# Cross-attention scores: the two heads offset by one maxima product, short key tile first, waits and one copy moved

**Profile.** The page is one execution under the profiler, slowest core; times in us unless marked ns, Lnnn a source line. Parts: engine busy times, 40 slices in busy tenths (PEclk is TensorE's granted clock), DMA queues, the critical chain, the costliest instruction groups (busy, mean ns, idle before and its releaser), DMA issues.

```text
span 2981.7 us, 71611 instructions
## 1 busy us (share of the span) xinstructions
PE 2765.3 (93%) x28248; PEld 2281.2 (77%) x28248; DVE 1956.2 (66%) x3986; ACT 1693.9 (57%) x3422; POOL 2121.2 (71%) x1708
## 2 busy tenths in 40 slices
PE   5699999999999999999999999999999999998371
PEld 3588888888888888888888888888888888886250
DVE  6667767767667667667667667677676677674104
ACT  2366666656656566666566566666565666663020
POOL 2277777777777777787777777777777777786305
PEclk8799999999999999999999999999999999998595
DMA  3100000000000000000000000000000000000032
GB/s 96 46 9 19 8 20 7 20 9 7 20 9 18 9 20 7 20 9 18 9 9 18 9 20 7 20 7 19 9 19 7 18 11 7 9 8 20 23 93 64
DMA packets 89908, 57.79 MB, mean 19 GB/s; under 512 B 14806, under 2 KB 87211, under 8 KB 89586
## 3 DMA queue, kind: packets, MB, share of 16 engines
q1 hardware_dynamic: 87538, 49.42, 5.7%
q0 software_dynamic: 2048, 3.91, 0.5%
HBM read 44.93 MB, written 8.65 MB: 18 GB/s over the span
## 4 chain that ended last, share of the span: by engine, by line
PE 82%; issue 5%; DVE 4%; POOL 3%; DMA 3%; ACT 2%; SPq 1%; POOLq 0%; DVEq 0%; ACTq 0%
PE ps L1343 28%; PE ps L1355 20%; PE ps L1323 7%; PE ps L1312 4%; PE ps L1313 3%; PE ps L1314 3%; PE ps L1296 3%; PE ps L1298 3%; PE ps L1297 3%; PE ps L1364 2%; PE ps L1373 2%; DMA shift_f<-row_shifts 2%; PE ps L1303 2%; DVE rden L1027 1%; PE ps L1460 1%
## 5 line engine op out<-in xcount | busy, mean ns | idle before, releaser
L616 POOL TENSOR_TENSOR key_sums<-key_sums,prob_T 128x512 f32<-128x512 f32 (+1 forms) x1408 | 1807.5, 1284 | 162.7 <-POOL key_sums L616 1.8
L1009 DVE TENSOR_REDUCE mx<-ps 128x1 f32<-128x400 f32 (+1 forms) x2048 | 1065.8, 569 | 209.4 <-PE ps L1323 184.0
L779 ACT ACTIVATE prob_T<-ps 128x512 f32<-128x512 f32 x1536 | 834.1, 596 | 172.9 <-PE ps L1343 155.5
L1355 PE MATMUL ps<-prob_T,v_sb 128*64 128x256 f32 (+1 forms) x6656 | 742.0, 380 | 2.3 <-ACT prob_T L782 2.3
L1355 PEld LDWEIGHTS ps<-prob_T,v_sb 128*64 128x64 f32 (+1 forms) x6656 | 478.7, 137 | 244.2 <-ACT prob_T L782 3.2
L1343 PE MATMUL ps<-shift,shift_w 64*128 64x256 f32 (+1 forms) x3328 | 505.3, 300 | 14.0 <-ACT heads_raw L768 7.5
L612 POOL TENSOR_TENSOR key_sums<-prob_T 128x512 f32<-128x512 f32 x128 | 165.9, 1296 | 451.5 <-ACT prob_T L779 451.5
L994 DVE SCALAR_TENSOR_TENSOR k_lo<-ps,bk_c,k_hi 128x400 fp32r<-128x400 f32 (+1 forms) x512 | 319.7, 635 | 233.2 <-ACT k_hi L736 233.2
L1343 PE MATMUL ps<-q_hi,k_hi 64*128 64x256 f32 (+1 forms) x3328 | 470.8, 279 | 0.0
L1343 PE MATMUL ps<-q_lo,k_hi 64*128 64x256 f32 (+1 forms) x3328 | 469.2, 278 | 0.0
L1343 PE MATMUL ps<-q_hi,k_lo 64*128 64x256 f32 (+1 forms) x3328 | 467.7, 277 | 0.0
(11 more groups left out here) (172 smaller groups left out, 3458.6 us busy)
## 6 DMA issues: line engine op xcount, KB each, us to landing
shift_f<-row_shifts SPq DMA_DIRECT2D x256, 64.0 KB, 2.6
ctx_raw<-in_ctx_dram SPq DMA_DIRECT2D x16, 768.0 KB
row_shifts<-nm_T SPq DMA_DIRECT2D x512, 0.5 KB
tables<-in_L_ffn_W_dram SPq DMA_DIRECT2D x16, 256.0 KB, 3.3
slots_in<-zeros SPq DMA_DIRECT2D x32, 64.0 KB
xs<-in_x_dram SPq DMA_DIRECT2D x8, 256.0 KB, 3.1
xres<-in_x_dram SPq DMA_DIRECT2D x8, 256.0 KB, 2.9
v_sb<-slots_in SPq DMA_DIRECT2D x8, 256.0 KB, 2.7
```

What stands on the lines that cost most here:

```text
L616: op = nc.gpsimd.tensor_tensor(acc[0:rows, :, :], acc[0:rows, :, :], prob_T[0:rows, :, k, :], ALU.add)
L779: nc.scalar.activation(prob_T[:, h, 2 * i:2 * i + 2, :].rearrange("p k t -> p (k t)"), ps[:, bank, :], ACT.Exp).then_inc(ring_act, 1)
L1009: v.tensor_reduce(mx[:, qt, h, c:c + 1], ps[:, at.bank("mx", r, c, qt, h), 0:WID[c]], AX.X, ALU.max).then_inc(ring_dve, 1)
L1355: last = mm(ps[h * DH:h * DH + DH, bank, 0:T], v_sb[0:rows, r % NJ // 2 % 2, k, v0 + h * DH:v0 + h * DH + DH], prob_T[0:rows, h, k, :], st ...
```

**Old kernel.**

- median of 3 runs: 2986.05 us
- profiled execution, its own time: 2983.51 us
- profiled execution, span: 2981.7 us
- TensorE (PE) products busy: 2765.3 us, 93%
- TensorE weight loads (PEld) busy: 2281.2 us, 77%
- GpSimd (POOL) busy: 2121.2 us, 71%
- VectorE (DVE) busy: 1956.2 us, 66%
- ScalarE (ACT) busy: 1693.9 us, 57%

**Task.**

```python
q = (x @ Wq + bq).reshape(b, 256, 16, 64)          # b = 16 sequences, 16 heads of 64
k = (ctx @ Wk + bk).reshape(b, 1601, 16, 64)       # 1601 keys in each sequence
v = (ctx @ Wv + bv).reshape(b, 1601, 16, 64)
scores = einsum('bqhd,bkhd->bhqk', q, k) * 64 ** -0.5
attn = softmax(scores, axis=-1)
y = einsum('bhqk,bkhd->bqhd', attn, v).reshape(b, 256, 1024) @ Wo + bo
```

**Modification.** The short tile (65 keys) becomes unit 0, and units 1 to 6 hold the pairs of full tiles. Within a unit the second head's steps come one product behind the first's: a maxima product of the second head stands where the second head's first step stood, and the maxima product of the first head stands before the second head's last step. Each bank is waited for on its own, where its first product is issued. The waits for the keys and the queries (`kh_ok`, `qh_ok`) at each maxima product are replaced by one wait at the first unit of a slot. The maxima, the exponentials and GpSimd's sums follow the new order, and ScalarE copies the denominators' sums before the shift.

```diff
@@ batch_fills
-            if following:
-                maximum(s + 1, unit)
             if i < UNITS:
-                for h in range(2):
-                    put("act", "s", s, i, h)
+                put("act", "s", s, i, 0)
+            if following:
+                maximum(s + 1, unit, 1)
+            if i < UNITS:
+                put("act", "s", s, i, 1)
+            if following:
+                maximum(s + 1, unit, 0)
@@ GpSimd, sum_keys
-                for k in range(1, KT):
+                for n, k in enumerate([1, KT - 1] + list(range(2, KT - 1))):
@@ ScalarE, exps
-                wait(act, key_sum, at.n(12, s - 1, min(2 * i + 1, 12)))
+                wait(act, key_sum, at.n(12, s - 1, (2, 1)[i] if i < 2 else 2 * i))
@@ ScalarE, batch
-                    if following:
-                        shift_out(at, s + 1)
...
                     if before:
                         sums_out(at, s - 1)
+                    if following:
+                        shift_out(at, s + 1)
@@ VectorE, maxima
-                    for h in range(2):
+                    for h in (1, 0):
@@ TensorE
-            def maximum(at, r, c, qt):
-                pe.wait_ge(kh_ok, at.n(4, r, c + 1))
-                pe.wait_ge(qh_ok, at.n(1, r, 1))
-                banks = banks_of(at, *[("mx", r, c, qt, h) for h in range(2)])
-                for h in range(2):
-                    lanes = slice(h * DH, h * DH + DH)
-                    mm(ps[:, banks[h], 0:WID[c]], ...
+            def maximum(at, r, c, qt, h):
+                bank, = banks_of(at, ("mx", r, c, qt, h), also=[("k", r, 3), ("q", r)] if (c, qt) == (0, 0) else [])
+                lanes = slice(h * DH, h * DH + DH)
+                mm(ps[:, bank, 0:WID[c]], ...
-            def score_unit(at, s, i):
-                banks = banks_of(at, *[("s", s, i, h) for h in range(2)],
-                                 also=[("k", s, 3), ("q", s)] if i == 0 else [])
...
-                    for step in range(4):
-                        for h in range(2):
...
+            def score_unit(at, s, i, unit):
+                tiles = [2 * i - 2, 2 * i - 1] if i else [KT - 1]
+                steps = [(n, k, step) for n, k in enumerate(tiles) for step in range(4)]
+                first, = banks_of(at, ("s", s, i, 0), also=[("k", s, 3), ("q", s)] if i == 0 else [])
+                if i == 0:
+                    pe.wait_ge(shift_ok, at.n(1, s, 1))
+                for at_step, part in enumerate(steps):
+                    ahead = score_step(s, 0, first, *part)
+                    if at_step == 0:
+                        if unit:
+                            maximum(at, s + 1, *unit, 1)
+                        second = bank_of(at, "s", s, i, 1)
+                    else:
+                        score_step(s, 1, second, *steps[at_step - 1])
+                ahead.then_inc(rows_full[0], 1)
+                if unit:
+                    maximum(at, s + 1, *unit, 0)
+                score_step(s, 1, second, *steps[-1]).then_inc(rows_full[1], 1)
```

More of the change, by code:

```diff
@@ L72, in batch_fills, with maximum @@
     put = lambda owner, *key: fills.append((key, owner))
-    def maximum(r, unit):
-        for h in range(2):
-            put("dve", "mx", r, *unit, h)
+    def maximum(r, unit, h):
+        put("dve", "mx", r, *unit, h)
     if kind == "start":
@@ L86, in batch_fills @@
         for unit in MAX_UNITS:
-            maximum(0, unit)
+            maximum(0, unit, 1)
+            maximum(0, unit, 0)
         for c in range(4):
@@ L606, in sum_keys @@
                     wait(pool, ring_full, at.full("den", s - 2))
-                for k in range(1, KT):
+                for n, k in enumerate([1, KT - 1] + list(range(2, KT - 1))):
                     if k % 2 == 0 or k == 1:
-                        _, count = at.freed("s", s, k // 2, 1)
+                        _, count = at.freed("s", s, max(1, (k // 2 + 1) % UNITS), 1)
                         pool.wait_ge(ring_act, count)
@@ L613, in sum_keys @@
                     else:
-                        pool.wait_ge(key_sum, at.n(12, s, k - 1))
+                        pool.wait_ge(key_sum, at.n(12, s, n))
                         rows = KREM if k == KT - 1 else P
@@ L777, in exps @@
                     bank = at.bank("s", s, i, h)
-                    if i < UNITS - 1:
-                        nc.scalar.activation(prob_T[:, h, 2 * i:2 * i + 2, :].rearrange("p k t -> p (k t)"),
+                    if i > 0:
+                        nc.scalar.activation(prob_T[:, h, 2 * i - 2:2 * i, :].rearrange("p k t -> p (k t)"),
                                              ps[:, bank, :], ACT.Exp).then_inc(ring_act, 1)
@@ L1012, in row_shift @@
             def row_shift(at, r, qt):
-                _, count = at.freed("mx", r, 3, qt, 1)
+                _, count = at.freed("mx", r, 3, qt, 0)
                 dve.wait_ge(ring_dve, count)
@@ L1315, in values @@
                 last.then_inc(ring_full, 1)
-            def maximum(at, r, c, qt):
-                pe.wait_ge(kh_ok, at.n(4, r, c + 1))
-                pe.wait_ge(qh_ok, at.n(1, r, 1))
-                banks = banks_of(at, *[("mx", r, c, qt, h) for h in range(2)])
-                for h in range(2):
-                    lanes = slice(h * DH, h * DH + DH)
-                    mm(ps[:, banks[h], 0:WID[c]], q_hi[r % 2][lanes, qt * P:qt * P + P],
-                       k_hi[r % 2][lanes, KEY0[c]:KEY0[c] + WID[c]], start=True, stop=True).then_inc(rows_full[h], 1)
@@ L1326, in score_unit @@
-            def score_unit(at, s, i):
-                banks = banks_of(at, *[("s", s, i, h) for h in range(2)],
-                                 also=[("k", s, 3), ("q", s)] if i == 0 else [])
+            def maximum(at, r, c, qt, h):
+                bank, = banks_of(at, ("mx", r, c, qt, h), also=[("k", r, 3), ("q", r)] if (c, qt) == (0, 0) else [])
+                lanes = slice(h * DH, h * DH + DH)
+                mm(ps[:, bank, 0:WID[c]], q_hi[r % 2][lanes, qt * P:qt * P + P],
+                   k_hi[r % 2][lanes, KEY0[c]:KEY0[c] + WID[c]], start=True, stop=True).then_inc(rows_full[h], 1)
@@ new lines, in score_step @@
+            def score_step(s, h, bank, n, k, step):
+                rows = P if k < KT - 1 else KREM
+                lanes, cols = slice(h * DH, h * DH + DH), slice(k * P, k * P + rows)
+                keys_part = (shift_w[lanes, 0:rows], k_hi[s % 2][lanes, cols], k_hi[s % 2][lanes, cols],
+                             k_lo[s % 2][lanes, cols])[step]
+                query_part = (shift, q_hi[s % 2], q_lo[s % 2], q_hi[s % 2])[step]
+                return mm(ps[0:rows, bank, n * T:n * T + T], keys_part, query_part[lanes, :],
+                          start=(step == 0), stop=(step == 3))
@@ L1331, in score_unit @@
+            def score_unit(at, s, i, unit):
+                tiles = [2 * i - 2, 2 * i - 1] if i else [KT - 1]
+                steps = [(n, k, step) for n, k in enumerate(tiles) for step in range(4)]
+                first, = banks_of(at, ("s", s, i, 0), also=[("k", s, 3), ("q", s)] if i == 0 else [])
                 if i == 0:
                     pe.wait_ge(shift_ok, at.n(1, s, 1))
-                tiles = [k for k in (2 * i, 2 * i + 1) if k < KT]
-                rows = P if i < UNITS - 1 else KREM
@@ L1335, in score_unit @@
-                for n, k in enumerate(tiles):
-                    cols = slice(k * P, k * P + rows)
-                    for step in range(4):
[L1338 to L1346, removed]
+                for at_step, part in enumerate(steps):
[6 more added lines that the diff above has]
+                        score_step(s, 1, second, *steps[at_step - 1])
@@ L1381, in batch @@
                     for i, unit in enumerate(MAX_UNITS):
-                        if following:
-                            maximum(at, s + 1, *unit)
                         if i < UNITS:
-                            score_unit(at, s, i)
+                            score_unit(at, s, i, unit if following else None)
+                        elif following:
+                            maximum(at, s + 1, *unit, 1)
+                            maximum(at, s + 1, *unit, 0)
                     if s == 6 and more:
@@ L1414, in _ @@
             for unit in MAX_UNITS:
-                maximum(at, 0, *unit)
+                maximum(at, 0, *unit, 1)
+                maximum(at, 0, *unit, 0)
             for c in range(4):
```

**Estimate beforehand.** TensorE was taken to bound the slot, in a loop with ScalarE in the score units. The sum was 2986 - 70 (waits) - 5 (issue) + 15 (pairing) = 2926 us, with a range of 2872 to 2976 us.

**Effect.** Run time went down by 2.2%.

The kernel after takes 2921.57 us (median, 2920.9 to 2922.53), against 2987.92 us for the kernel before in the same comparison: a ratio of 0.978, with a 95% interval of 0.977 to 0.980. It is 66 us faster, and the forecast was 2926 us.

The account below looks back on a forecast made before the run.

Parts of the forecast that it names:

- The loop: Score units: every second unit's scores wait for exponentials of two units earlier, 357 times, 73.0 us; the offset breaks this.
- The step that failed: Score units: with the loop broken by the heads' offset, 70 us of the 94.8 us of waits are gained.
- The 94.8 us: TensorE's waits for exponentials: 73.0 us at score products and 21.8 us at the values' first product behind the last unit.
- ScalarE's pace: Score units: four exponentials take 2.22 us, then 0.27 us of waiting; a narrow margin below TensorE's 2.26 us for two units.
- The short tile first and the later shift copy free a few microseconds more: Unit order and ScalarE's copy order: a gain of a few microseconds, with no number in the sum.
- The pairing: Unequal products of two heads side by side, twice a unit: 50 us lost, one chance in three, 15 us in the mean.
- The issue: A slot's first maxima product: its 52.0 us of issue mostly move to the first score product; 5 us counted as gained.
- the first term: Score units: the 70 us counted as gained from the 94.8 us of waits for exponentials.
- the second: Short tile first and later shift copy: a few microseconds more freed, with no number in the sum.

**Why the prediction was right in its number and wrong in its parts.**

The main cause of the 66 us is that TensorE waits less for ScalarE's exponentials in the score stage, which falls from 8.44 to 7.92 us a slot while the other stages stay; the 73.0 us that score products had waited for them, at every second unit, are no longer in the list of waits. Three parts of the change are needed for the whole gain: the heads' offset (without it 2952.4 us instead of 2921.6), the short tile first (without it 2963.8 us) and the denominators copied before the shift (without it 2949.4 us). The losses from undoing one part add up to 101 us, more than the 66 us gained, so no part has a price of its own: with any two of them the kernel is 23 to 37 us faster than before, with the offset alone 7.7 us.

- The loop. The prediction said that every second unit waits because both exponentials of a unit and TensorE's next unit follow each other, and that the offset breaks this. The loop is shown twice: with the heads side by side again, scores wait 252 times for exponentials, and the sixteen score products of such a unit take 1.11 us instead of 0.95 us; with the offset order kept but both banks waited for at the start of a unit, 28 us are lost. The offset frees only the first head of it. In the kernel after, the second head's first weight load still starts 0.05 us behind the exponential that frees its bank (medians, from the fourth of the seven units on), and such units start 1.14 to 1.21 us apart instead of 1.13 us.
- The step that failed is the next one: that the offset by itself turns 70 of the 94.8 us of waits into time. Made alone in the kernel before, it takes the time from 2986.7 to 2979.0 us, 7.7 us. Besides the second head's wait in each unit, the end of the stage took the gain back: the values' first product then needs the bank of the twelfth full exponential, where it needed the eleventh's in the kernel before. The first of the twelve starts 1.3 to 1.4 us into the stage (averages of the two runs that have the offset and the short tile last), they take 6.87 us, and the values' first product starts 0.05 us behind the last of them. Taking a wait out of a loop moved it in part to the loop's end. No run says how much of the 70 us went to each of the two.
- The 94.8 us themselves. The prediction counted 21.8 us of them as the values' first product waiting for an exponential. The trace before does not bear that out: the exponential it needs had ended 0.19 us earlier on average. With the heads side by side and the short tile first it had ended 0.56 us earlier, and the idle time was the same, 21.5 us; in the kernel after 28.7 us stand there. ScalarE's pace was misread as well: the four exponentials in 2.22 us hold idle time that the view joins. Two back to back start 0.49 us apart, so ScalarE alone would need about 1.98 us for two units (an estimate, four times that), and the margin to TensorE's 2.26 us was not narrow.
- "The short tile first and the later shift copy free a few microseconds more" was too small by far. On top of the offset, the later copy (run together with the fewer waits, which are worth nothing in the kernel after) takes the time from 2979.0 to 2963.8 us, and the short tile first from there to 2921.6 us. With the short tile in front, the values' first product needs the tenth full exponential and not the twelfth, which ends 7.66 us into the stage and not 8.21 us. The page before held a hint that was passed over: the shift's DMA with 2% and the reciprocals with 1% of the chain that ended last.
- The order of the copies matters more in the faster kernel. Before, ScalarE's copy of the attention's product (`heads_raw`), which waits for the reciprocals and so for the shift's copy, started 0.69, 0.65 and 1.41 us into the stage (medians) in slots 0, 4 and 6 of a batch, 0.17 us in the others, and only slot 6 was long (8.9 us against 8.25 to 8.43 us). With the offset and the short tile in place but the old copy order, it starts about 1.4 us into the stage in all three and each is long (8.40 to 8.61 us against at most 7.94 us).
- The pairing. A loss of 50 us was given one chance in three, 15 us in the mean. It did not come: where nothing is waited for, a unit with the offset takes 1.14 us, one with equal pairs 1.13 us. The Trainium skill says in "TensorEngine Tiling (Array Packing)", Key Properties, that tiles operate independently and that different tiles can load weights and multiply in parallel; these two numbers agree with it for products of unequal length.
- The issue. That the 52.0 us at a slot's first product mostly move to the score product was right: they are 56.0 us there, 6.0 us of them in one case. The 5 us counted as saved did not come, as about 0.4 us a slot stands there before and after; with the waits at the maxima put back the kernel took 2920.2 us. The Trainium skill says in the same section that a change of tiling mode drains TensorE; this gap stands where products that split the columns (128*64) are followed by products that split the rows (64*128). No run here shows whether that is its cause.

So 2926 us was near 2921.6 us by luck: the first term was too large by about what the second was too small. The range held by such a cancellation.

The Trainium skill also says in "TensorEngine Tiling (Array Packing)", PSUM Bottleneck, that tiling speeds up TensorE but not the reading of PSUM, which may become the limit after a fourfold speed-up. The trace after agrees only in part: the second head's scores do wait for ScalarE's reading of their bank and start 0.05 us behind it, but ScalarE is not at its limit, with exponentials 0.49 us apart back to back, two a unit, against units of 1.13 to 1.21 us.

What stays open: the short tile alone and the copy order alone, in the kernel before, were not run. What makes the idle time of about 0.2 us ahead of the values' first product is not shown either.

**What to carry to other kernels.**

When a wait in a loop between two engines is taken out, ask what the second engine's work ends in: draw its start, its own pace without gaps, and the first product that needs its last result, and only then count the waits as gain. A view that joins or leaves out short gaps can hide a wait that stands in every unit: set the start of a product against the end of what frees its bank. In a ring of banks, the place of a small tile decides which reading the next stage waits for; here undoing it cost 42 us, and undoing the offset 31 us. A copy that waits for a DMA should not stand ahead of one whose input is there, and the faster the rest gets, the more such an order can cost.

**What the runs showed that had not been expected.**

Two products on the two row halves of TensorE need not be equally long to overlap: 400 columns beside 256 cost hardly more than equal pairs over a unit (1.14 against 1.13 us). Moving one wait by one score product and one maxima product, with the instruction order unchanged, was worth 28 us. Two more waits that are already met, at 2048 products, cost nothing that these runs resolve (2920.2 against 2921.6 us).
